# Splitting the low parts of the gate/up weights between VectorE and GpSimd, with the folds and six attention weight splits at other places in the order

## The edit

The low parts of gate/up blocks 2 to 5 are made by VectorE, those of 0, 1, 6 and 7 by GpSimd as before. The sums of the down weights are spread over blocks 0 to 5, and the four fold products come after gate/up blocks 6 and 7 and down products 1 and 2, where they came after blocks 3, 4, 7 and down product 2. Of the six first attention weight splits three (q 0, k 0, q 1) go behind gate/up blocks 9, 10 and 11; the other three stay after the `value` step of block 8.

```diff
+WEIGHTS_FIRST = [("q", 0), ("k", 0), ("q", 1), ("k", 1), ("v", 0), ("o", 0)]
+POOL_BLOCKS = (0, 1, 6, 7)
...
     add("consts")
-    for piece in range(4):
+    add("ug_hi", 2)
+    add("ug_lo", 2)
+    for piece in (0, 1, 2):
         add("dn_sum", piece)
-    for j in (2, 3):
-        add("ug_split", j)
-    for n in (0, 1):
-        gate_up(n, [("dn_sum", 4 + 2 * n)])
-        add("dn_sum", 5 + 2 * n)
-        add("ug_split", 4 + n)
-    for n in (2, 3):
-        gate_up(n, [("dn_pair", n - 2, 0)])
-        add("dn_pair", n - 2, 1)
-        add("ug_split", 4 + n)
+    add("ug_hi", 3)
+    for n in range(5):
+        gate_up(n, [("ug_lo", n + 3), ("ug_hi", n + 4)] if n < 2 else [])
+        if n == 2:
+            add("ug_lo", 5)
+        if 2 <= n < 4:
+            add("ug_split", n + 4)
+        add("dn_sum", n + 3)
+    gate_up(5, [("dn_pair", 0, 0), ("dn_pair", 0, 1)])
+    add("dn_pair", 1, 0)
+    add("dn_pair", 1, 1)
+    add("up_gate", 6)
     add("dn_fold", 0)
-    gate_up(4, [("fold_scale", 0)])
+    add("fold_scale", 0)
+    add("hid_split", 6)
     add("fold_hi", 0)
+    add("fold_lo", 0)
+    add("up_gate", 7)
+    add("dn_fold", 1)
+    add("fold_scale", 1)
+    add("hid_split", 7)
+    add("fold_hi", 1)
     add("dn_pair", 2, 0)
-    add("dn_fold", 1)
-    gate_up(5, [("fold_lo", 0)])
-    add("fold_scale", 1)
-    add("fold_hi", 1)
+    add("fold_lo", 1)
     add("dn_pair", 2, 1)
-    gate_up(6, [("fold_lo", 1)])
+    for n in range(2):
+        add("down", n, None)
     add("ln1_stats", 2)
-    gate_up(7, [("dn_pair", 3, 0)])
-    add("dn_pair", 3, 1)
     add("dn_fold", 2)
     add("fold_scale", 2)
     add("fold_hi", 2)
+    add("dn_pair", 3, 0)
+    add("dn_pair", 3, 1)
     add("ln1_stats", 3)
     add("fold_lo", 2)
-    for n in range(3):
-        add("down", n, None)
+    add("down", 2, None)
     add("dn_fold", 3)
+    add("ln1_apply", 2)
     add("fold_scale", 3)
     add("fold_hi", 3)
-    for part in (2, 3):
-        add("ln1_apply", part)
+    add("ln1_apply", 3)
     add("fold_lo", 3)
...
     for n in range(JC, JC + LEAD):
         gate_up(n)
+        if n > JC:
+            add("weight", *WEIGHTS_FIRST[n - JC - 1])
...
             add("value", 0)
-        if n == JC:
-            for w in (("q", 0), ("k", 0), ("q", 1), ("k", 1)):
-                add("weight", *w)
-            for w in (("v", 0), ("o", 0)):
+            for w in WEIGHTS_FIRST[3:]:
                 add("weight", *w)
...
+        def ug_lo_part(engine, j):
+            return engine.tensor_tensor(ug_place(j, LO), raw_ug[:, j, :], ug_place(j, HI).bitcast(F32), ALU.subtract)
...
+                elif kind == "ug_lo":
+                    dve.wait_ge(ug_hi, a[0] + 1)
+                    ug_lo_part(nc.vector, a[0]).then_inc(dve_ug_lo, 1)
```

More of the change, by code:

```diff
@@ L672, in build @@
         ug_hi, ug_lo, had_set = sem("ug_hi"), sem("ug_lo"), sem("had_set")
+        dve_ug_lo = sem("dve_ug_lo")
         dn_summed, ws_in = sem("dn_summed"), sem("ws_in")
@@ L817, in _ @@
                     sp.wait_ge(fold_lo, len(FOLDS))
-                    sp.wait_ge(ug_lo, JC)
+                    sp.wait_ge(ug_lo, 4)
+                    sp.wait_ge(dve_ug_lo, 4)
                     for n in range(RAW):
@@ L846, in _ @@
                     pool.wait_ge(ug_hi, n + 1)
-                    nc.gpsimd.tensor_tensor(ug_place(n, LO), raw_ug[:, n, :], ug_place(n, HI).bitcast(F32),
-                                            ALU.subtract).then_inc(ug_lo, 1)
+                    ug_lo_part(nc.gpsimd, n).then_inc(ug_lo, 1)
                 elif kind in ("ln1_stats", "ln2_stats", "ln3_stats"):
@@ L1070, in _ @@
                     if a[0] < JC:
-                        pe.wait_ge(ug_lo, a[0] + 1)
+                        pe.wait_ge(*((ug_lo, POOL_BLOCKS.index(a[0]) + 1) if a[0] in POOL_BLOCKS else (dve_ug_lo, a[0] - 1)))
                     if a[0] % JC == 0:
@@ L1129, in weight @@
                     act.wait_ge(fold_lo, len(FOLDS))
-                    act.wait_ge(ug_lo, JC)
+                    act.wait_ge(ug_lo, 4)
+                    act.wait_ge(dve_ug_lo, 4)
                 slot = weight_slot(kind, pair)
@@ L1191, in _ @@
                         nc.scalar.activation(had[:, n, :], raw_had[:, :], ACT.Copy, scale=scale).then_inc(had_set, 1)
-                elif kind == "ug_split":
+                elif kind in ("ug_split", "ug_hi"):
                     ug_split(*a)
```

## What the kernel has to compute

```python
def ffn(x):                                   # HIDDEN 256, INTER 1024
    x = fwht(x * SU_ug) / SCALE               # Walsh-Hadamard over 256
    up = x @ W_up.T * (Wscale_ug[:INTER] * SCALE)
    gate = x @ W_gate.T * (Wscale_ug[INTER:] * SCALE)
    h = silu(gate) * up
    h = fwht(h * SU_dp) / SCALE               # Walsh-Hadamard over 1024
    return h @ W_down.T * (Wscale_dp * SCALE)

def attn(x):
    q, k, v = x @ Wq.T, x @ Wk.T, x @ Wv.T    # 16 heads of 128
    s = clip(q @ k.T / sqrt(128), -1024, 1024) + alibi_causal
    return (softmax(s) @ v) @ Wo.T

x = x + 0.5 * ffn(layernorm(x))
x = x + attn(layernorm(x))
x = x + 0.5 * ffn(layernorm(x))
```

## Baseline

| engine | busy us | share of the span |
|---|---|---|
| PE (TensorE products) | 294.8 | 93% |
| DVE (VectorE) | 190.3 | 60% |
| ACT (ScalarE) | 143.3 | 45% |
| POOL (GpSimd) | 91.9 | 29% |

### Profiler output for the unedited kernel

One profiled execution on the slowest core, in us unless ns is written; L12 is line 12 of the kernel. 1 busy time (PEld: TensorE's weight loads), 2 busy tenths in 40 slices (PEclk: granted clock), 3 DMA queues, 4 the chain that ended last, 5 costly groups with the idle time before them and its releaser, 6 DMA issues.

```text
span 315.8 us, 4853 instructions; the slowest of 8 cores (312.9 to 315.8 us)
## 1 busy us (share of the span) xinstructions
PE 294.8 (93%) x1806; PEld 258.5 (82%) x1806; DVE 190.3 (60%) x449; ACT 143.3 (45%) x291; POOL 91.9 (29%) x95
## 2 busy tenths in 40 slices
PE   8993999999669999997999999999999999998996
PEld 3871789888468978996988989889987899896896
DVE  4899488674122487588755757736765487416343
ACT  3634342334433326647744465624575345313441
POOL 2534001010740031835604761103547034001000
PEclk9997899999967999999999999999999999999999
DMA  6940000920260000212202320000356000000000
GB/s 186 303 144 0 2 2 31 290 63 2 50 147 4 0 17 3 66 66 53 83 3 66 102 70 31 2 0 2 100 191 210 1 3 0 2 0 0 2 0 33
DMA packets 8182, 18.40 MB, mean 58 GB/s; under 512 B 1120, under 2 KB 2016, under 8 KB 7776
## 3 DMA queue, kind: packets, MB, share of 16 engines
q1 hardware_dynamic: 7728, 17.96, 18.6%
q10 hardware_dynamic: 432, 0.14, 0.2%
HBM read 15.48 MB, written 2.36 MB: 56 GB/s over the span
## 4 chain that ended last, share of the span: by engine, by line
PE 79%; DVE 10%; ACT 3%; issue 3%; POOL 2%; DMA 1%; POOLq 0%; DVEq 0%; ACTq 0%
PE bank L68 23%; PE bank L70 22%; PE bank L69 22%; PE bank L925 5%; PE bank L1015 2%; PE bank L528 2%; PE bank L1035 1%; DMA w_raw<-in_wo 1%; POOL w_split L860 1%; DVE raw_dn L1250 1%; DVE ffn_hid L573 1%; DVE p_t L1334 1%; DVE prob L1321 1%; DVE sum_dn L1250 1%; ACT ffn_hid_t L581 1%
## 5 line engine op out<-in xcount | busy, mean ns | idle before, releaser
L866 POOL TENSOR_SCALAR prob<-prob,inv_sum 128x128 f32<-128x128 f32 (+7 forms) x32 | 24.0, 750 | 87.0 <-DVE inv_sum L1416 86.9
L860 POOL TENSOR_TENSOR w_split<-w_raw,w_split 128x512 fp32r<-128x512 f32 x32 | 40.8, 1289 | 22.4 <-ACT w_split L1145 22.4
L68 PE MATMUL bank<-ffn_y_t,w_ug 128*128 128x512 f32 (+1 forms) x100 | 37.8, 378 | 0.1
L69 PE MATMUL bank<-ffn_y_t,w_ug 128*128 128x512 f32 (+1 forms) x100 | 36.0, 360 | 0.0
L70 PE MATMUL bank<-ffn_y_t,w_ug 128*128 128x512 f32 (+1 forms) x100 | 35.9, 359 | 0.0
L68 PE MATMUL bank<-keys,q_abs 128*128 128x512 f32 (+3 forms) x96 | 33.4, 348 | 0.9 <-DVE minus_max L1321 0.9
L573 DVE SCALAR_TENSOR_TENSOR ffn_hid<-bank,vec,ffn_silu 128x512 f32<-128x512 f32 (+1 forms) x24 | 15.8, 659 | 30.5 <-PE bank L70 17.2
L68 PE MATMUL bank<-p_t,value 128*128 128x512 f32 (+1 forms) x96 | 33.4, 348 | 0.5 <-DVE p_t L1334 0.3
L70 PE MATMUL bank<-p_t,value 128*128 128x512 f32 (+1 forms) x96 | 33.3, 347 | 0.0
L69 PE MATMUL bank<-p_t,value 128*128 128x512 f32 (+1 forms) x96 | 33.2, 346 | 0.0
L70 PE MATMUL bank<-keys,q_abs 128*128 128x512 f32 (+3 forms) x96 | 32.9, 342 | 0.0
(11 more groups left out here) (121 smaller groups left out, 765.9 us busy)
## 6 DMA issues: line engine op xcount, KB each, us to landing
raw_ug<-in_ug SPq DMA_DIRECT2D x8, 256.0 KB, 10.5
w_dn_spill<-q_abs SPq DMA_DIRECT2D x1, 2048.0 KB, 9.6
w_raw<-in_wq SPq DMA_DIRECT2D x8, 256.0 KB, 2.9
w_raw<-in_wk SPq DMA_DIRECT2D x8, 256.0 KB, 2.6
w_raw<-in_wv SPq DMA_DIRECT2D x8, 256.0 KB, 2.7
w_raw<-in_wo SPq DMA_DIRECT2D x8, 256.0 KB, 2.7
q_abs<-w_dn_spill SPq DMA_DIRECT2D x1, 2048.0 KB, 9.0
xs<-in_x SPq DMA_DIRECT2D x4, 256.0 KB, 7.3
```

The source lines that it names most:

```text
L68: nc.tensor.matmul(out, lhs[HI], rhs[HI], start=start, stop=False, **kw)
L69: nc.tensor.matmul(out, lhs[HI], rhs[LO], start=False, stop=False, **kw)
L860: nc.gpsimd.tensor_tensor(split(*a, LO), w_raw[:, n % RAW, :], split(*a, HI).bitcast(F32), ALU.subtract).then_inc(w_lo, 1)
L866: nc.gpsimd.tensor_scalar(row, row, inv_sum[:, u % KT:u % KT + 1], 1.0, ALU.mult, ALU.mult)\
```

## Timing with the edit

Faster: a run takes 3.3% less time than it did.

The changed kernel is faster: the ratio of its time to that of the kernel before is 0.967 (95% interval 0.961 to 0.973). The median of its runs is 313.88 us (307.38 to 321.25), beside 325.13 us (318.52 to 332.29) for the kernel before in the same runs. Some executions of both kernels had the clock of a whole die held down, and the ratio leaves them out; the undisturbed executions took 307.38, 307.69 and 308.97 us beside 318.52 and 318.61 us, which is 10.6 us less on the mean. The profiled execution took 307.69 us, with a span of 305.9 us on the slowest core (core 1; before it was core 2).

A forecast was written before the change was run, and what follows sets the result against it. TensorE was taken to bound both places by standing still, not by its products. Gains of about 3.5 us, 9 us and 1 to 1.5 us summed to 13.5, 12 counted, taking 317.64 us to 306 us, range 300 to 320.

The forecast's parts named there:

- a sum of 12 us: Both places together: 13.5 us, of which 12 were counted, since later stages may give a little back.
- the second place: Attention weight splits around gate/up blocks 9 to 11: q and wk product 9 us earlier, clock worth 1 to 1.5 us.
- The second pause: TensorE's standstill before the q and wk product at 94.56 us; product forecast at about 85.5 us, 9 us earlier.
- ScalarE standing in a row of splits until the load of wo lands: Before the q and wk product: ScalarE's weight splits last until wo lands at 90.70 us; silu and q items queue behind.
- The first pause: TensorE's 4.87 us stop ahead of the first fold product, until VectorE has its sums; net gain about 3.5 us.
- the wait ahead of the first down product: New wait behind the second fold, for its scale, high and low parts: some 2.5 us of chain.
- VectorE is mostly no longer slowed by GpSimd's low parts: Ahead of the first fold: with four low parts given to VectorE, collisions stretching a 0.68 us sum to 1.80 mostly go.
- the fold was expected to find its sums done: First fold, moved behind gate/up block 6: sums should be done by then, which frees 4.87 us.
- the last fold: Last of the fold products in the first place: forecast to wait perhaps 0.8 us.
- the clock, counted as 2 us won back: After the first pause: granted clock averaging 0.57 over 30 to 35 us; about 2 us to be freed.
- its bad case: First down product's wait loses the clock, early splits delay gate/up and only move the second pause: about 318 us.
- the first place: Around the first fold and first down product: 4.87 us and about 2 us of clock freed, net about 3.5 us.

## Looking back

### Why the prediction was right in the time, and where it missed

The prediction was 306 us from a sum of 12 us; the executions that the ratio rests on took 307.4 to 309.0 us, 10.6 us less than before on the mean. The main cause of the gain is the second place alone: with only three of the first six attention weight splits moved in among the gate/up blocks, and the rest of the kernel as before, the ratio was 0.966, or 10.9 us. With only the low parts, sums and folds changed it was 0.996, or 1.3 us.

**The second pause, foreseen at 9 us and 1 to 1.5 us of clock: right in size.** The product of q and wk was put at about 85.5 us and starts at 84.5 us, where it stood at 94.56 us; the clock was 0.55 over 85 to 90 us and is 1.00. The sum of about 10 us was met by 10.9 us. But the clock of 85 to 90 us, from which the 1 to 1.5 us were read, lies ahead of that product and so within its 9 us. What comes on top is the low clock behind the product, 0.66 over 95 to 100 us before and 1.00 after: about 1.7 us, an estimate from 5 us at 0.66. The clock is no small term either: of the time that core 2 lost between 80 and 100 us before, standing still makes 5.9 us and the low clock about 4 us (an estimate from busy time and clock in the windows).

**Its reason, ScalarE standing in a row of splits until the load of wo lands: only a part.** TensorE stood still three times, for 2.15, 0.93 and 2.81 us. Only the last was ScalarE's row; the first two ended just after GpSimd, busy with the value split until 82.5 us, had made the low parts of q 0 and q 1. With the splits of k 1, v 0 and o 0 moved back behind the q and a items and none moved forward, ScalarE was free at 81.10 us, and the kernel gained 3.8 us of the 10.9. GpSimd was still busy with the value split until 82.12 us and made q 0 and q 1 after it, TensorE waited 2.16 and 0.49 us for them, and the granted clock went to 0.50 over 85 to 95 us. Moving splits forward removes both, the waits for loads on ScalarE and the late low parts on GpSimd, and so the pause behind which the clock fell. The other 7 us are GpSimd's waits and the clock behind them: in the kernel with the splits moved back TensorE still stands still for 2.65 us on core 7 and loses about 6.3 us to the low clock, and 3.6 and 2.9 us on core 2 (estimates from the windows). No run held the clock up with GpSimd's waits in place.

**The first pause, foreseen to bring 3.5 us net: mis-sized, it brought about 1 us.** The first residual sum starts 0.85 us earlier on core 1 and 1.26 us on core 2. One term was right: the wait ahead of the first down product, put at 2.5 us, is 2.85 us. One was half right: that VectorE is mostly no longer slowed by GpSimd's low parts. GpSimd makes two late ones where it made four, and each still stretches an operation of VectorE from 0.68 to 1.8 us. The terms that failed: the fold was expected to find its sums done, and still waits 1.21 us; the last fold was expected to wait 0.8 us, and TensorE is busy 4.97 of 5 us around it; and the clock, counted as 2 us won back, falls again behind the new wait (0.66 over 40 to 45 us). With unused products put into that wait the clock stayed at 1.00 and 1.5 us came back. With these the sum reads 4.87 + 2 - 1.21 - 2.85 - 1.5 = 1.3 us, near what was measured. The prediction had named a lost clock only in its bad case, not as a price of the 2.5 us wait that it foresaw.

That the total came so close is in part luck: the first place was counted 2.5 us too high, and the 1.5 us taken off the sum of 13.5 us, meant for later stages, covered a part of that. No run shows that the later stages gave anything back.

What share of the 1 us is due to VectorE's low parts and what to the new places of the folds was not tried.

### What to carry to other kernels

When a transfer-fed preparation step stands in the in-order queues of two engines, move it into a stretch where both have room, before its buffers and its results are wanted; here that was worth 10.9 us, while taking only the loads out of the way was worth 3.8 us. Price a pause of TensorE with the half clock that may follow it: the 2.85 us wait cost 1.5 us more than its own length on most cores, and a few unused products in it took that back. Where a change shortens one wait, look for the one it makes: 4.87 us became 1.21 and 2.85 us. Look at every core before a pause is called harmless or costly, since the same wait kept the clock on one core and lost it on the others.

### What was not expected of the hardware

Short pauses could be enough to lose the clock: behind a wait of 2.85 us in the changed kernel, and behind one of 2.16 us in the kernel with the three splits that wait for loads moved back, the granted clock went to half its full level, 1.2 of 2.4 GHz; each time TensorE had been busy before the pause and was working again when it fell. But the same wait did not always lose it: in the changed kernel the clock fell on seven cores and stayed at 1.00 on core 5 (wait of 2.86 us), and with only the low parts, sums and folds changed it fell on four cores and stayed on four (2.83 to 2.85 us on all eight). What decides it was not tried. With products in the wait, pauses of 1.21 and 0.47 us left it at 1.00, on all eight cores. The Trainium skill, page "TensorE: Matmul & The Clock Gate", section "What's actually happening", names these two levels of the clock; the windows of one microsecond inside the low stretch of the changed kernel (core 1) agree, with 0.50 in three in a row:

```profile
41.00:42.00 1.00, 0.46 (x2) 0.46 (x3) 1.00 (x4) 0.00 (x0) 0.00 (x0) 0.81 0.00 0
42.00:43.00 1.00, 1.00 (x7) 1.00 (x6) 0.90 (x5) 0.00 (x0) 0.00 (x0) 0.50 0.00 0
43.00:44.00 1.00, 1.00 (x6) 1.00 (x6) 0.00 (x0) 0.00 (x0) 0.69 (x1) 0.50 0.00 0
44.00:45.00 1.00, 1.00 (x6) 1.00 (x6) 0.00 (x0) 0.00 (x0) 0.00 (x0) 0.50 0.00 0
45.00:46.00 1.00, 1.00 (x10) 1.00 (x9) 0.00 (x0) 0.00 (x0) 0.00 (x0) 0.98 0.00 0
```
